# Last quarter of a row block stored and reloaded in two halves, the last four chunk transposes and the fold half a slot to one slot earlier

### What is the reference?

```python
B_sel = B[adapter_ids]; A_sel = A[adapter_ids]
Bx  = einsum('bni,bri->bnr', x, B_sel)            # rank 16
h   = einsum('bnr,bor->bno', Bx, A_sel)
routing   = softmax(h @ gate_w.T)                 # 8 experts
in_scale  = routing @ in_channel_scale
out_scale = routing @ out_channel_scale
out = x + (h * in_scale) @ sign(weight).T * out_scale + bias
```

### What does the change do?

Chunks 12 to 15 are transposed in slots 4, 5, 5 and 6 (before: 5, 5, 6 and 6), the fourth product and the fold stand in slot 7 (before: 8), and with `FOLD` the whole softmax is one slot earlier. `PTR` stays at slot 14. The last quarter of an entry's rows is stored as two pieces of two token tiles, 512 KB each, the first as soon as the tiles of slots 12 and 13 are done; each half is loaded again when its own store has landed. PE waits for both halves of the load.

```diff
-        FIRST = {1: 5, 2: 7, 3: 9, 4: 11, 5: 12, 6: 14, 11: 16, 12: 17, 13: 18, 15: 19}
-        SECOND = {0: 4, 1: 6, 2: 8, 3: 10, 5: 13, 6: 15}
+        FIRST = {1: 5, 2: 7, 3: 9, 4: 11, 5: 13, 6: 15, 11: 16, 12: 17, 13: 18, 15: 19}
+        SECOND = {0: 4, 1: 6, 2: 8, 3: 10, 4: 12, 5: 14}
...
-        GROUP = {1: 0, 3: 1, 5: 2, 8: 3}
-        FOLD = 8
+        GROUP = {1: 0, 3: 1, 5: 2, 7: 3}
+        FOLD = 7
...
-            def load_x(src, par, q):
-                sp.dma_start(xb[:, par, :, q * QW:(q + 1) * QW],
-                             src[:, :, q * QW:(q + 1) * QW]).then_inc(x_in[par][q], 16)
+            def load_x(src, par, q, tiles=slice(0, T)):
+                sp.dma_start(xb[:, par, tiles, q * QW:(q + 1) * QW],
+                             src[:, tiles, q * QW:(q + 1) * QW]).then_inc(x_in[par][q], 16)
+            halves = [slice(0, T // 2), slice(T // 2, T)]
...
+                    if q == Q - 1:
+                        for h, tiles in enumerate(halves):
+                            sp.wait_ge(out_ok, k.at(UN, OSB + T * q + tiles.stop))
+                            sp.dma_start(here[:, tiles, q * QW:(q + 1) * QW],
+                                         xb[:, k.par, tiles, q * QW:(q + 1) * QW]).then_inc(stored_half[k.par][h], 16)
+                        if ahead2:
+                            for h, tiles in enumerate(halves):
+                                sp.wait_ge(stored_half[k.par][h], k.half(16, 16))
+                                load_x(after, k.par, q, tiles)
                         continue
...
-                    pe.wait_ge(x_in[par][u // CQ], loaded)
+                    pe.wait_ge(x_in[par][u // CQ], 2 * loaded if u // CQ == Q - 1 else loaded)
```

More of the change, by code:

```diff
@@ L166, in adaln_ffn @@
         x_in = [[sem(f"x_in{i}_{q}") for q in range(Q)] for i in range(2)]
-        stored = [[sem(f"stored{i}_{q}") for q in range(Q)] for i in range(2)]
+        stored = [[sem(f"stored{i}_{q}") for q in range(Q - 1)] for i in range(2)]
+        stored_half = [[sem(f"stored{i}_last{h}") for h in range(2)] for i in range(2)]
         osplit = sem("osplit")
@@ L292, in entry, with load_x_last @@
                 return dram[bass.ds(b, 1)].rearrange("b p t h -> (b p) t h")
-            def load_x(src, par, q):
-                sp.dma_start(xb[:, par, :, q * QW:(q + 1) * QW],
-                             src[:, :, q * QW:(q + 1) * QW]).then_inc(x_in[par][q], 16)
+            def load_x(src, par, q, tiles=slice(0, T)):
+                sp.dma_start(xb[:, par, tiles, q * QW:(q + 1) * QW],
+                             src[:, tiles, q * QW:(q + 1) * QW]).then_inc(x_in[par][q], 16)
+            halves = [slice(0, T // 2), slice(T // 2, T)]
+            def load_x_last(src, par):
+                for h in halves:
+                    load_x(src, par, Q - 1, h)
             sp.dma_start(idrow[:], ids.rearrange("(a b) -> a b", a=1)).then_inc(ids_in, 16)
@@ L307, in _ @@
                     first = entry(x_v, 0)
-                if w in X_LOAD:
+                if w in X_LOAD and X_LOAD[w] == Q - 1:
+                    load_x_last(first, 0)
+                elif w in X_LOAD:
                     load_x(first, 0, X_LOAD[w])
@@ L325, in _ @@
             second = entry(x_v, 1)
-            for q in range(Q):
+            for q in range(Q - 1):
                 load_x(second, 1, q)
+            load_x_last(second, 1)
             def last_block(k, here, q):
@@ L336, in last_block @@
                         sp.dma_start(here[:, t:t + 1, q * QW:(q + 1) * QW],
-                                     xb[:, k.par, t:t + 1, q * QW:(q + 1) * QW]).then_inc(stored[k.par][q], 16)
+                                     xb[:, k.par, t:t + 1, q * QW:(q + 1) * QW]).then_inc(stored_half[k.par][t // 2], 16)
                 if q < Q - 1:
@@ L349, in body @@
                         continue
+                    if q == Q - 1:
[7 more added lines that the diff above has]
+                                load_x(after, k.par, q, tiles)
+                        continue
                     sp.wait_ge(out_ok, k.at(UN, OSB + T * (q + 1)))
@@ L359, in _ @@
             for par in range(2):
-                for q in range(Q):
-                    split = par == 1 and q == Q - 1
-                    sp.wait_ge(stored[par][q], 16 * (NB // 2 + (T - 1 if split else 0)))
+                for q in range(Q - 1):
+                    sp.wait_ge(stored[par][q], 16 * (NB // 2))
+                for h in range(2):
+                    sp.wait_ge(stored_half[par][h], 16 * (NB // 2 + (1 if par == 1 else 0)))
         @block.gpsimd
```

### Where does the old version spend its time?

The page is one execution under the profiler, slowest core; times in us unless marked ns, Lnnn a source line. Parts: engine busy times, 40 slices in busy tenths (PEclk is TensorE's granted clock), DMA queues, the critical chain, the costliest instruction groups (busy, mean ns, idle before and its releaser), DMA issues.

```text
span 405.9 us, 6137 instructions
## 1 busy us (share of the span) xinstructions
PE 377.5 (93%) x1982; PEld 199.2 (49%) x1982; DVE 211.7 (52%) x407; ACT 212.0 (52%) x354; POOL 249.4 (61%) x241
## 2 busy tenths in 40 slices
PE   0779999999999999999999999999999999999794
PEld 0746555555554545455545455455445455454341
DVE  5623234156942445457943345457933345458895
ACT  0677885456744234456734244466734244455452
POOL 3351024999899342299899241399899251399163
PEclk9969999999999999999999999999999999999998
DMA  7999996908664253267575354267576344263267
GB/s 216 420 407 413 409 422 213 347 10 282 229 241 176 103 209 124 100 227 274 210 235 186 118 189 149 100 228 251 210 215 223 122 167 170 103 225 127 105 260 257
DMA packets 40957, 87.98 MB, mean 217 GB/s; under 512 B 4698, under 2 KB 5850, under 8 KB 38618
## 3 DMA queue, kind: packets, MB, share of 16 engines
q1 hardware_dynamic: 40922, 87.53, 59.2%
HBM read 53.67 MB, written 33.55 MB: 215 GB/s over the span
## 4 chain that ended last, share of the span: by engine, by line
PE 69%; DMA 7%; issue 6%; POOL 6%; DVE 5%; ACT 5%; SPq 2%; POOLq 0%; ACTq 0%; DVEq 0%
PE ps_m L884 21%; PE ps_pre L1059 19%; PE ps_x_T L861 11%; DMA x_rows<-in_L_ffn_weight_dram 7%; PE ps_p_T L870 6%; PE ps_oscale L1057 5%; POOL x_rows L440 5%; PE ps_pre L884 3%; DVE ps_pre L838 2%; DVE x_rows L829 2%; ACT scaled L540 1%; PE ps_p_T L878 1%; ACT scaled L624 1%; SPq L315 1%; PE ps_p_T L893 1%
## 5 line engine op out<-in xcount | busy, mean ns | idle before, releaser
L440 POOL TENSOR_TENSOR x_rows<-x_rows,bias_rows 128x512 f32<-128x512 f32 x128 | 158.0, 1270 | 10.8 <-DMA bias_rows<-in_L_ffn_bias_dram 10.8
L838 DVE TENSOR_TENSOR ps_pre<-ps_pre,scaled 128x512 f32<-128x512 f32 x120 | 83.7, 698 | 143.7 <-ACT scaled L624 102.3
L1059 PE MATMUL ps_pre<-m_rows,p_T 128*128 128x512 f32 x256 | 130.8, 591 | 0.0
L514 ACT ACTIVATE x_T<-ps_x_T 128x512 f32<-128x512 f32 x128 | 74.9, 597 | 98.8 <-PE ps_x_T L861 98.2
L884 PE MATMUL ps_m<-sign_w_T,g_parts 128*128 128x512 fp8e4 x448 | 104.2, 380 | 0.7 <-ACT scaled L624 0.7
L624 ACT ACTIVATE scaled<-ps_oscale 128x512 f32<-128x512 f32 x120 | 71.4, 595 | 31.7 <-PE ps_oscale L1057 31.6
L861 PEld LDWEIGHTS ps_x_T<-ident,x_rows 128*128 128x128 f32 x512 | 61.1, 142 | 54.7 <-issue 39.9
L829 DVE TENSOR_TENSOR x_rows<-ps_pre,x_rows 128x512 f32<-128x512 f32 x120 | 82.8, 690 | 3.2
L466 POOL TENSOR_TENSOR g_parts<-g_full,g_parts 128x512 f16<-128x512 f32 x24 | 27.8, 1160 | 85.4 <-ACT g_parts L508 85.4
L861 PE MATMUL ps_x_T<-ident,x_rows 128*128 128x128 f32 x512 | 76.9, 279 | 0.1
L884 PEld LDWEIGHTS ps_m<-sign_w_T,g_parts 128*128 128x128 f16 x448 | 42.7, 98 | 57.3 <-issue 14.4
(11 more groups left out here) (111 smaller groups left out, 176.5 us busy)
## 6 DMA issues: line engine op xcount, KB each, us to landing
x_rows<-in_x_dram SPq DMA_DIRECT2D x32, 1024.0 KB, 5.1
out_dram<-x_rows SPq DMA_DIRECT2D x31, 1024.0 KB, 4.2
x_rows<-in_L_ffn_weight_dram SPq DMA_DIRECT2D x16, 1024.0 KB, 10.8
a_cols<-in_L_cond_A_dram SPq DMA_DIRECT2D x1, 1024.0 KB, 5.5
m_rows<-in_L_cond_B_dram SPq DMA_DIRECT2D x1, 1024.0 KB, 7.2
bias_rows<-in_L_ffn_bias_dram SPq DMA_DIRECT2D x1, 1024.0 KB, 9.8
out_dram<-x_rows SPq DMA_DIRECT2D x4, 256.0 KB, 3.1
out_scale_stack<-p_T SPq DMA_DIRECT2D x9, 32.0 KB
```

Of the source, the lines that this page charges most:

```text
L440: nc.gpsimd.tensor_tensor(xs, xs, biasb[:, q * QW:(q + 1) * QW], ALU.add).then_inc(xbias_ok, 1)
L514: nc.scalar.activation(xT[:, u % XTB], psT[:, u % 2, :].rearrange("p (t n) -> p t n", t=T), ACT.Copy).then_inc(xT_ok, 1)
L838: V.tensor_tensor(to, pre, by, ALU.mult).then_inc(mul_done, 1)
L1059: mm(psPre[:, bank(k, s)], pT[:, k.par, t, :], m[:, sl], start=True, stop=True).then_inc(pre_done, 1)
```

### What were the times without the change?

| what | value |
|---|---|
| profiled execution, its own time | 407.71 us |
| its span | 405.9 us |
| PE busy | 377.5 us (93%) |
| DVE busy | 211.7 us (52%) |
| ACT busy | 212.0 us (52%) |
| POOL busy | 249.4 us (61%) |
| store of a quarter, 1024 KB, median from issue to landing | 4.2 us |
| load of a quarter, 1024 KB, median from issue to landing | 5.1 us |
| chain that ended last, share on PE | 69% |

### What happened to the run time?

New time over old: 0.9929, so faster.

The median fell from 410.13 us to 406.88 us (six runs each, beside each other): a ratio of 0.9929, 95% interval 0.9902 to 0.9955. A second comparison on another occasion gave 406.42 us and 0.9936 (0.9915 to 0.9957). The profiled executions lie closer together: 407.71 us with a span of 405.9 us before, 407.09 us with 405.3 us after. Only 2 of the 75 timed executions of before were as fast as its profiled one, while all 12 of after lie between 406.20 and 407.09 us. So the two traces show the mechanism on a lucky execution of before, and the size has to come from the medians: 3.25 us in the first comparison, 2.21 us (408.63 less 406.42) in the second.

What follows compares the result with a forecast made beforehand. PE, busy for 93% of the span, was taken to bound the kernel. Gains of 2.2 us (three short-entry waits) and 1.4 us (the last one) sum to 3.6 us: 409.75 less 3.6 gives 406.2 us, range 404.8 to 409.3 us.

Steps and rivals of the forecast that it cites:

- The path that it named, the wait at slot 14: PE's transposes of the softmax results wait for DVE's last small softmax operations: 4.3 us in four waits, one per short entry.
- long entries did gain nothing: In the long entries PE has no gap that the change could fill, so no gain was forecast there.
- the three waits of 0.75 us vanish (2.2 us): At slot 14 of the three short entries before the last, PE's waits for the softmax end, 2.2 us in all.
- The results come 1.4 us earlier: One slot is DVE's multiplication and addition, 0.70 + 0.69 us; the last short entry's 2.05 us wait keeps about 0.65 us.
- wanted at about 271.6 us: Chunk 12, begun at 272.61 before, is needed about a microsecond sooner; no wait for its rows was expected.
- the whole quarter landed by 271.3 us: The whole load before chunk 12, issued at 266.18, had landed by 271.3, using the page's 5.1 us for a load.
- The halves were to land about two microseconds sooner: Halved store and load of the last quarter land about two microseconds sooner, only to keep chunk 12 from waiting.

### Why was the prediction right, and which of its terms were not?

**The main cause of the outcome is the softmax one slot earlier in the four short entries.** With the new slots alone, and whole stores and loads, the kernel took 407.17 us beside 409.14 us, ratio 0.9958 (0.9939 to 0.9977). With the halved stores and loads alone it took 408.77 us, ratio 0.9990 (0.9973 to 1.0007), which is no measurable change. In the trace, PE's waits at slot 14, where it transposes the softmax results, fell from 4.3 us to 0.3 us, and 1.4 us of other waits appeared in their place.

**The forecast of 406.2 us and of a gain of 3.6 us agrees with 406.88 us and 3.25 us, but the sum behind it was mis-sized.** The path that it named, the wait at slot 14, was the right one, and long entries did gain nothing. The trace gives the four short entries 1.80 us, half of the 3.6 us, so that the total came out is in part luck: when both kernels were compared a second time, the medians were 2.21 us apart. Two terms were too large.

- *"the three waits of 0.75 us vanish (2.2 us)"*: in the three short entries ahead of the last one, PE's wait for the softmax was to end. The waits there shrank to 0.46 us each, and two of the entries became 0.28 us shorter, the first one 0.16 us: 0.72 us in place of 2.2. Under the wait for DVE another stretch without work lay hidden. The profile of after names ACT's copy of the scale as its releaser, and the code has such a wait at slot 13, ahead of the conditional products that make the new matrix; it stands there also where those products are skipped. But the copy ends 0.04 us after PE's last product (198.18 against 198.14 us in the second short entry), and the transposes start 0.41 us after the copy. In that time PE's queue, held until then, takes the branch around the skipped products, 0.2 us of it. So most of the 0.46 us is what the queue still has to do once the copy lets it go; an earlier copy, or a kernel without this wait or this branch, was not tried. The prediction had taken the length of a wait for what its removal is worth, without asking what PE would wait for next.
- *"The results come 1.4 us earlier"*: the whole of the last short entry's gain. In the last short entry the last softmax operation stands 35.20 us behind slot 14 of the entry before (378.34 less 343.14), where it stood 36.28 us behind (379.02 less 342.74): 1.08 us earlier. That entry became 1.08 us shorter, not 1.4 us. A slot was sized by DVE's work in it, 0.70 + 0.69 us. But the fold, the sum from which the softmax starts, is PE's, and DVE cannot start before it; PE's bare slot is a scale product and a product, 0.22 + 0.86 = 1.08 us. The 0.68 us that DVE idles ahead of the fold's slot moved along instead of being used up.

**Early in one place and late in another gives the size of each part.** With the earlier chunks kept and only the last short entry early, the kernel took 408.06 us, against 406.42 us for the whole change on the same chip: 1.64 us for three short entries. The traces say the same: those three entries are 0.55 us shorter each in the whole change (36.30 us against 36.85 us for the second, for one), 1.65 us. But before the change that entry took 36.58 us: moving the chunks while the fold stays costs 0.27 us, because it leaves a slot with nothing between two scale products (1.34 us where 1.08 us of work stands). The fold in slot 7 fills that place, and the net is the 0.28 us. With all entries early but the last short one the time was 408.54 us, 2.12 us over the whole change, of which the trace shows 1.35 us in that entry (36.86 against 35.51 us); the rest belongs to what stays open.

**The halves did what they were said to do, and little more.** The forecast saw chunk 12, the first that PE transposes of the last quarter, wanted at about 271.6 us and the whole quarter landed by 271.3 us. That was a margin of nothing, and with the new slots and whole quarters chunk 12 did wait 0.2 us in one of the three short entries that follow a long one; that entry took 36.72 us, and 36.30 us with halves, where chunk 12 did not wait. The halves were to land about two microseconds sooner. In the place that the forecast looked at, the first half's load goes out at 263.06 us, the second half's at 266.22 us, and that one lands 4.1 us later, at 270.3 us; the whole load of before went out at 266.18 us and landed 5.2 us later, at 271.4 us. Counted from slot 14 of the entry before (252.69 us in after, 252.03 us in before) that is 1.8 us sooner, and chunk 12, at 272.18 us, comes 1.9 us behind it.

Halving the store did not halve its time: in the trace of after a 1024 KB store takes 4.2 us from issue to landing by the median, and the second 512 KB half of the stores ahead of such loads 3.5 to 3.7 us. The median of all fourteen 512 KB stores is longer, 6.3 us; the half issued at 252.39 us, for one, took 6.2 us, and a load issued at 250.99 us was still on its way then. The Trainium skill, "DMA: Bandwidth & Descriptors", section "Anatomy of one DMA", gives one transfer a fixed part of about 2.0 us beside a part that grows with its bytes, for another way of issuing than SyncE's. The small saving here, 0.5 to 0.7 us for half the bytes, points the same way.

**What the forecast did not see is a small loss in a long entry.** With the softmax earlier, the additions of the third quarter come behind more of its operations on DVE. That quarter's store of the first entry went out 28.31 us behind the first scale product (107.50 less 79.19) instead of 27.27 us (105.93 less 78.66). The load that waits for it went out 2.2 us later (34.37 us behind the same product instead of 32.16 us), and chunk 8, the first of that load, kept PE waiting 0.40 us, up to 120.15 us. That entry lost 0.59 us. In the second profiled execution of the whole change it lost 0.20 us (161.41 less 107.10, 54.31 us), without a wait for that load among the waits listed.

**What stays open.** By the traces the short entries win 1.8 us, and the first long one gives back 0.59 or 0.20 us. By the medians the slots alone win 1.97 us, and the whole change 2.21 us and 3.25 us. The rest lies in the executions of before, which spread from 407.68 to 412.68 us and whose medians in four comparisons were 408.49 to 410.13 us, whereas after keeps within 0.9 us. The granted clock of PE does not go with that spread: of the executions of before with a clock on record the three longest, 412.68, 411.44 and 411.29 us, had 0.989, 0.988 and 0.988, the two shortest, 407.68 and 407.71 us, 0.992 and 0.988. Neither covering the longest wait with idle matmuls (ratio 1.000), nor that together with the halves (0.9994, runs within 1.1 us) brought it back. Whether the last tenths of a per cent belong to the pair of halves and new slots, or to the noise of before, is not settled; the intervals of the slots alone and of the whole change overlap.

### What carries over to other kernels?

Before you count a wait as won, look for the next wait of the same engine in the same place: three waits of 0.74 us gave 0.28, 0.28 and 0.16 us, because a stretch of 0.46 us without work lay hidden under each. The length of such a stretch is not all waiting for the releaser that the profile names: here the named copy ended 0.41 us before PE went on. When a chain is moved by one slot, size the slot by the engine that starts the chain, and put something into the slot that the moved work leaves. Compare medians of several executions before you trust the difference of two traces: one profiled execution of before was faster than nearly all its timed ones.

### What was not expected of the hardware?

In the run with the halves alone (slots as before), PE's granted clock fell right behind the 2.05 us wait of the last short entry. Stretches of that run (bounds in us, width, busy us and instructions of PE, PEld, DVE, ACT and POOL, then the granted clock, the DMA share and GB/s):

```profile
376.00:380.00 4.00, 1.95 (x6) 0.45 (x4) 3.90 (x14) 1.19 (x2) 1.55 (x2) 1.00 0.11 41
380.00:384.00 4.00, 4.00 (x13) 2.25 (x14) 2.57 (x5) 1.95 (x4) 0.00 (x0) 0.57 0.89 330
384.00:388.00 4.00, 4.00 (x13) 1.68 (x12) 3.70 (x6) 1.99 (x4) 1.14 (x1) 1.00 0.28 104
```

And its PE timeline there:

```profile
379.95 0.66 PE L916 MATMUL ps_p_T<-ident,p_rows 128*128 128x128 f32 x4 [2.05 <-DVE routing_parts L791]
...
381.23 1.91 PE L1082 MATMUL ps_pre<-m_rows,p_T 128*128 128x512 f32 x2
```

A granted clock of 0.57 means that most of the stretch ran at the lower level, 1.2 GHz; the first product took 1.91 us instead of 1.02 us, and from slot 14 to the end of the span it took 27.45 us (407.4 less 379.95) instead of 26.57 us. In the profiled execution of before the clock stayed at 1.00 behind the same wait, and in that of the run with the softmax early in all entries but this one too. So it happens in some executions only. In the twelve executions of the run with the halves alone time and mean granted clock go together (the three longest, 409.26 to 409.98 us, had 0.976 to 0.984, the three shortest, 407.95 to 408.18 us, 0.986 to 0.995); in those of before they do not. Filling the wait moved the median of before by nothing (ratio 1.000, 0.9982 to 1.0018), so the clock is not what sets that median.
